# Both shared-expert halves ahead of the routed blocks, routed rows scattered by token and rank

**Profile.** One profiled execution on the slowest core, in us unless ns is written; L12 is line 12 of the kernel. 1 busy time (PEld: TensorE's weight loads), 2 busy tenths in 40 slices (PEclk: granted clock), 3 DMA queues, 4 the chain that ended last, 5 costly groups with the idle time before them and its releaser, 6 DMA issues.

```text
span 833.5 us, 11239 instructions
## 1 busy us (share of the span) xinstructions
PE 758.7 (91%) x3771; PEld 625.2 (75%) x3771; DVE 602.6 (72%) x1023; ACT 296.4 (36%) x863; POOL 284.5 (34%) x261
## 2 busy tenths in 40 slices
PE   3889999999999999999999999999979649899974
PEld 2777887888788788878878888887867437667753
DVE  6879887885988788688878868887986673233337
ACT  2633433432443443244344424433353212222220
POOL 3563234331623533162353316234132022333143
PEclk9989999999999999999999999999999869999997
DMA  8201021001101100210110011010093514356546
GB/s 343 95 32 52 1 77 51 2 1 75 50 0 75 50 0 0 75 50 0 75 49 2 0 75 50 0 40 1 23 383 134 192 49 147 104 163 165 139 142 199
DMA packets 21362, 65.89 MB, mean 79 GB/s; under 512 B 3171, under 2 KB 3299, under 8 KB 18902
## 3 DMA queue, kind: packets, MB, share of 16 engines
q1 hardware_dynamic: 17574, 53.20, 17.3%
q0 software_dynamic: 3760, 12.32, 5.8%
HBM read 53.19 MB, written 12.32 MB: 79 GB/s over the span
## 4 chain that ended last, share of the span: by engine, by line
PE 67%; DVE 22%; ACT 4%; issue 4%; DMA 2%; POOL 0%; DVEq 0%; ACTq 0%; POOLq 0%
PE bank_ps L552 16%; PE bank_ps L554 16%; PE bank_ps L553 16%; PE bank_ps L808 6%; PE bank_ps L663 4%; PE bank_ps L825 3%; PE bank_ps L671 3%; ACT sb_probs L955 2%; DVE sb_probs L1305 2%; DVE sb_rope_b L1276 2%; DVE sb_rope_b L1275 2%; DVE sb_rope_a L1274 2%; DVE sb_capped L1284 2%; PE bank_ps L794 2%; DMA sb_gather_x<-rows_scratch,sb_token_i 2%
## 5 line engine op out<-in xcount | busy, mean ns | idle before, releaser
L955 ACT ACTIVATE sb_probs<-sb_capped,sb_neg_max 128x128 f32<-128x128 f32 x256 | 99.8, 391 | 94.0 <-DVE sb_neg_max L1289 94.0
L1103 POOL TENSOR_TENSOR sb_q_t<-sb_rope_a,sb_rope_b 128x512 f32<-128x512 f32 x64 | 82.5, 1289 | 121.5 <-DVE sb_rope_b L1276 121.5
L552 PE MATMUL bank_ps<-sb_act_hi,sb_wq_lo 128*128 128x512 f32 x256 | 104.3, 407 | 4.7 <-DVE sb_rope_b L1276 4.7
L552 PE MATMUL bank_ps<-sb_wo_hi,sb_o_lo 128*128 128x512 f32 x256 | 101.5, 397 | 2.3 <-DVE sb_o_lo L1317 2.2
L554 PE MATMUL bank_ps<-sb_act_hi,sb_wq_hi 128*128 128x512 f32 x256 | 101.0, 394 | 0.0
L553 PE MATMUL bank_ps<-sb_act_lo,sb_wq_hi 128*128 128x512 f32 x256 | 100.4, 392 | 0.0
L554 PE MATMUL bank_ps<-sb_wo_hi,sb_o_hi 128*128 128x512 f32 x256 | 99.8, 390 | 0.0
L553 PE MATMUL bank_ps<-sb_wo_lo,sb_o_hi 128*128 128x512 f32 x256 | 99.7, 389 | 0.0
L963 ACT CAST sb_o_hi<-bank_ps 128x512 fp32r<-128x512 f32 x64 | 37.6, 588 | 116.5 <-PE bank_ps L554 116.5
L1070 POOL TENSOR_TENSOR sb_wq_lo<-sb_wq_raw,sb_wq_hi 128x512 fp32r<-128x512 f32 x32 | 41.4, 1294 | 102.3 <-ACT sb_wq_hi L884 102.3
L948 ACT CAST sb_probs_hi<-bank_ps 128x512 fp32r<-128x512 f32 x64 | 37.6, 588 | 98.2 <-PE bank_ps L671 98.2
(11 more groups left out here) (226 smaller groups left out, 1582.6 us busy)
## 6 DMA issues: line engine op xcount, KB each, us to landing
sb_wq_raw<-wq SPq DMA_DIRECT2D x8, 1024.0 KB, 4.8
sb_wo_raw<-wo SPq DMA_DIRECT2D x8, 1024.0 KB, 4.8
sb_res<-w SPq DMA_DIRECT2D x16, 512.0 KB, 7.0
y_scratch<-sb_routed_y SPq DMA_DIRECT2D x31, 256.0 KB, 2.0
sb_res<-w SPq DMA_DIRECT2D x16, 257.0 KB, 7.6
sb_wkv_raw<-wkv SPq DMA_DIRECT2D x8, 512.0 KB, 5.7
sb_acc<-x SPq DMA_DIRECT2D x2, 1024.0 KB, 8.9
rows_scratch<-sb_q_t SPq DMA_DIRECT2D x8, 256.0 KB, 6.1
```

What stands on the lines that cost most here:

```text
L552: pe.matmul(out_ap, st_lo, mv_hi, start=first, stop=False)
L955: ins = nc.scalar.activation(probs[:, s % 2, j, :], capped[:, s % 2, j, :], ACT.Exp, bias=neg_max[:, s % 2, j:j + 1], scale=1.0, accum_out ...
L1103: nc.gpsimd.tensor_tensor(dst, rope_a[:, part, :], rope_b[:, part, :], ALU.add).then_inc(roped, 1)
```

**Old kernel.**

| | us |
|---|---|
| time, median of three | 834.89 |
| the profiled execution's own time | 835.77 |
| its span | 833.5 |
| TensorE matmul busy over the span | 758.7 (91%) |
| VectorE busy | 602.6 (72%) |
| ScalarE busy | 296.4 (36%) |
| GpSimd busy | 284.5 (34%) |
| mean granted TensorE clock | 0.972 of full |
| share of the chain that ended last: TensorE, VectorE, DMA | 67%, 22%, 2% |
| store of a routed block (plain DMA), issue to landing | 2.0 |

**Computes.**

```python
x = x + attention(layernorm(x), ctx)             # 8 x 128 tokens, 512 wide
xt = layernorm(x).reshape(1024, 512)
scores = softmax(xt @ router_w + router_b) + router_bias
keep = the best 2 of 4 groups of experts         # 16 experts
idx = top_k(scores in keep, 2)
for e in range(16):                              # only gates of idx are not zero
    h = silu(xt @ w1[e] + b1[e]) * (xt @ w2[e] + b2[e])
    y += gate[:, e] * (h @ w3[e] + b3[e])
z = silu(xt @ sw1 + sb1) * (xt @ sw2 + sb2) @ sw3 + sb3   # shared, 256 wide: two halves of 128
out = x + y + z
```

**Modification.** Part 1 gets weight tiles of its own and is computed with part 0 ahead of the blocks. Both parts and the bias product add up in one PSUM bank per tile, so that `acc` takes one addition per tile. The place matmul finds for each block slot also the rank (first or second choice), and from token and rank a row of `y_scratch`; a block's output is scattered there by an indirect DMA from GpSimd, slots without a token to spare rows. After the last block sixteen plain DMAs bring the rows back in order. The buffers for fetched rows and for outputs are four each instead of two. The biases of the first two products come in one DMA of their own, and the last three experts' weights are loaded once the shared inner products are done.

```diff
-            for e in range(EARLY_RES, NE - 1):
+            for e in range(EARLY_RES, NEXT_RES):       # NEXT_RES is 13
                 load_res(e)
...
-            sp.wait_ge(logits_turned, 1)
-            load_res(NE - 1)
...
+            sp.wait_ge(h2_ready, 4)
+            sp.wait_ge(h_split, 4)
+            for e in range(NEXT_RES, NE):
+                load_res(e)
-            for i in range(NB):
-                sp.wait_ge(rt_y_copied, i + 1)
-                sp.dma_start(y_dram[i * P:(i + 1) * P, :], routed_y[:, i % 2, :]).then_inc(y_stored[i % 2], 16)
+            for n in range(YBUF):
+                sp.wait_ge(y_stored[n], 16 * len(range(n, NB, YBUF)))
+            sp.wait_ge(rt_out, NB)
             for b in range(B):
+                for k in range(TOP):
+                    first = (k * B + b) * P
+                    sp.dma_start(gather_y[:, k * B + b, :], y_dram[first:first + P, :]).then_inc(y_gathered[b], 16)
...
+                for part in range(2):                  # shared_out(b), before: one part a call
+                    product(dst, h_hi[h][:, part, tile_cols(b % TPH)], h_lo[h][:, part, tile_cols(b % TPH)],
+                            ew3_hi[part][:, :], ew3_lo[part][:, :], part == 0, False)
+                pe.matmul(dst, gates_t[h][:, tile_cols(b % TPH)], b3_split[0:BLOCKS, :], start=False, stop=True).then_inc(y_ready, 1)
...
             shared_inner(0, 0, 1)
+            shared_inner(1, 0, 0)
...
+            shared_inner(1, 0, 1)
             router(0)
             router(1)
             turn_logits()
...
+            shared_inner(0, 1, 0)
+            shared_inner(0, 1, 1)
+            shared_inner(1, 1, 0)
...
+            shared_inner(1, 1, 1)
...
+            for b in range(TPH):
+                shared_out(b)
             routed_turn(0)
+            for b in range(TPH, B):
+                shared_out(b)
             pe.wait_ge(experts_ready, 1)
...
-            for a in range(2):
-                shared_inner(1, 0, a)
-            pe.wait_ge(rt_h, NB)
-            for i in range(B):
-                ins = pe.transpose(bank[2 + i // TPH][0:NE + 1, tile_cols(i % TPH)], gates[:, i, 1:NX], ident[:, :])
-            ins.then_inc(gates_turned, 1)
-            for a in range(2):
-                shared_inner(1, 1, a)
-            pe.wait_ge(b3_split_done, 1)
-            for b in range(B):
-                shared_out(1, b)
...
+            def send_rows(i):
+                if i == 0:
+                    pool.wait_ge(rows_ready, 1)
+                pool.wait_ge(rt_y_copied, i + 1)
+                nc.gpsimd.indirect_dma_start(y_dram[:, :], bass.IndirectOffsetOnAxis(ap=row_i[:, i:i + 1], axis=0),
+                                             routed_y[:, i % YBUF, :], None).then_inc(y_stored[i % YBUF], 16)
...
             for i in range(NB):
-                if i == 10:
-                    shared_w(1)
-                if i == 12:
-                    shared_w3(1)
+                fetch_rows(i)
+                if i >= XBUF + 3:
+                    send_rows(i - XBUF - 3)
+            for i in range(NB - XBUF - 3, NB):
+                send_rows(i)
```

More of the change, by code:

```diff
@@ L45 @@
 NB = (TOP * T - NE) // P + NE
-CONSTS = 14
+CONSTS = 15
 BLOCKS_MAX = 32
@@ L59 @@
 HOTS_POOL = 3
+XBUF = 4
+YBUF = 4
+ROUND = float(3 << 22)
 EARLY, LATE = range(2)
@@ L188, in build @@
         rw_lo = little("rw_lo", [P, C, NE], F32R)
[L193 to L198, removed]
-        place_hot = at(52 * KB, "place_hot", [P, TOP * B, P], BF16)
[L201 to L205, removed]
+        gather_x = at(16 * KB, "gather_x", [P, XBUF, E])
+        routed_y = at(24 * KB, "routed_y", [P, YBUF, E])
+        turned_x = at(32 * KB, "turned_x", [P, 2, C, P])
+        routed_silu = at(36 * KB, "routed_silu", [P, 2, P])
+        routed_h = at(37 * KB, "routed_h", [P, 2, P])
+        routed_ht = at(38 * KB, "routed_ht", [P, 2, P])
+        gates_t = [at((48 + 2 * h) * KB, f"gates_t{h}", [BLOCKS, HALF], F32R) for h in range(2)]
+        place_hot = at(52 * KB, "place_hot", [P, TOP * B, P], BF16)
+        block_hot = at(56 * KB, "block_hot", [P, TOP * B, BLOCKS_MAX])
+        token_of = at(58 * KB, "token_of", [P, TOP * B, 3, BLOCKS_MAX], BF16)
+        b3_raw = at(62 * KB, "b3_raw", [BLOCKS, E])
+        h_hi = [at(first * KB, f"h_hi{h}", [P, 2, HALF], F32R) for h, first in enumerate((104, 88))]
+        h_lo = [at(first * KB, f"h_lo{h}", [P, 2, HALF], F32R) for h, first in enumerate((64, 92))]
         late = [68 * KB]
@@ L249, in build @@
         assert late[0] <= 80 * KB, late
[L251 to L265, removed]
+        ew_raw = [at(80 * KB, "ew_raw0", [P, 2, C, P]), at(200 * KB, "ew_raw1", [P, 2, C, P])]
+        ew3_raw = [at(84 * KB, "ew3_raw0", [P, E]), at(204 * KB, "ew3_raw1", [P, E])]
+        rw_sb = at(86 * KB, "rw_sb", [P, C, NE])
+        rb_sb = at(86 * KB + 256, "rb_sb", [P, NE])
+        rbias_sb = at(86 * KB + 320, "rbias_sb", [P, NE])
+        bias12 = at(86 * KB + 384, "bias12", [P, NX, 2])
+        ew_hi = [at(first * KB, f"ew_hi{part}", [P, 2, C, P], F32R) for part, first in enumerate((88, 188))]
+        ew_lo = [at(first * KB, f"ew_lo{part}", [P, 2, C, P], F32R) for part, first in enumerate((92, 192))]
+        ew3_hi = [at(first * KB, f"ew3_hi{part}", [P, E], F32R) for part, first in enumerate((96, 100))]
+        ew3_lo = [at(first * KB, f"ew3_lo{part}", [P, E], F32R) for part, first in enumerate((98, 102))]
+        silu_t = at(196 * KB, "silu_t", [P, 2, HALF])
+        logits_t = at(80 * KB, "logits_t", [NE, T])
+        RES = 2 * C * P + E
         res_at = 206 * KB - NE * RES * 4
@@ L358, in build @@
         order_ready = sem("order_ready")
[L359 to L362, removed]
+        ew_loaded = [sem(f"ew_loaded{part}") for part in range(2)]
+        ew3_loaded = [sem(f"ew3_loaded{part}") for part in range(2)]
+        bias12_loaded = sem("bias12_loaded")
         ew_hi_done = sem("ew_hi_done")
@@ L416, in turn_bank, with inner_bank, out_bank @@
                 return bank[4 + n % 4]
-            return bank[(0, 1, 2, 3, 2, 3, 4, 5)[n - 2 * B]]
+            return bank[n - 2 * B]
         def split_before(n):
             return n if n < STAGED[0] else n - len(STAGED)
-        def inner_bank(part, h, a):
-            return bank[(2 * h if part else 0) + a]
+        def inner_bank(part, a):
+            return bank[2 * part + a]
         def inner_before(part, h):
-            return part * 2 + h
-        def out_bank(part, b):
-            return bank[(4 if part else 2) + b % 4]
+            return h * 2 + part
+        def out_bank(b):
+            return bank[(4, 5, 2, 3)[b % 4]]
         def invert_std(engine, link, h):
@@ L605, in shared_inner @@
                         pe.wait_ge(ew_split, part * 2 + 2)
[L606 to L611, removed]
+                    else:
+                        pe.wait_ge(h_done, part + 1)
                 for c in range(C):
-                    ins = product(inner_bank(part, h, a)[:, :], ew_hi[:, a, c, :], ew_lo[:, a, c, :],
+                    ins = product(inner_bank(part, a)[:, :], ew_hi[part][:, a, c, :], ew_lo[part][:, a, c, :],
@@ L614, in shared_inner, with shared_out @@
                                   act_hi[:, c, half(h)], act_lo[:, c, half(h)], c == 0, c == C - 1)
                 ins.then_inc((h1_ready, h2_ready)[a], 1)
-            def shared_out(part, b):
+            def shared_out(b):
+                h = b // TPH
                 if b == 0:
-                    pe.wait_ge(ew3_split, part + 1)
+                    pe.wait_ge(ew3_split, 2)
+                    pe.wait_ge(gates_split, 2)
+                if b == 2:
+                    pe.wait_ge(h_done, 4)
@@ L621, in shared_out @@
                 if b % TPH == 0:
-                    pe.wait_ge(h_split, inner_before(part, b // TPH) + 1)
+                    pe.wait_ge(h_split, 2 * h + 2)
                 if b >= 4:
[L624 to L636, removed]
+                    pe.wait_ge(y_added, b - 3)
+                dst = out_bank(b)[:, :]
+                for part in range(2):
+                    product(dst, h_hi[h][:, part, tile_cols(b % TPH)], h_lo[h][:, part, tile_cols(b % TPH)],
+                            ew3_hi[part][:, :], ew3_lo[part][:, :], part == 0, False)
@@ L638, in router @@
+                if b == 0:
+                    pe.wait_ge(b3_split_done, 1)
+                pe.matmul(dst, gates_t[h][:, tile_cols(b % TPH)], b3_split[0:BLOCKS, :], start=False, stop=True).then_inc(y_ready, 1)
             def router(h):
+                pe.wait_ge(turned_split, split_before(2 * B + TPH + 1 if h == 0 else 3 * B))
                 for c in range(C):
-                    ins = product(bank[6 + h][0:NE, :], rw_hi[:, c, :], rw_lo[:, c, :], act_hi[:, c, half(h)],
+                    ins = product(bank[4 + h][0:NE, :], rw_hi[:, c, :], rw_lo[:, c, :], act_hi[:, c, half(h)],
@@ L770, in _ @@
             ins.then_inc(before_ready, 1)
-            pe.wait_ge(token_p_ready, 1)
```

(149 more changed lines are left out.)

163 lines of the change are left out of this document (69 added, 94 removed).

**Predicted.** The prediction took the blocks to be bound by TensorE at 3.25 us each; 7 us added at the start, less 8 in the blocks, less 12 or 13 in the tail, gave 821 us, 8 times in 10 between 814 and 829.

**After the run.** Faster: a run takes 2.2% less time than it did.

The changed kernel takes 816.57 us (median of four runs, 816.10 to 818.81), the kernel before 835.41 us beside it: a ratio of 0.9779, with a 95% interval of 0.9760 to 0.9797, so 18.8 us faster. The profiled execution took 816.7 us, with a span of 814.8 us.

The account below looks back on a forecast made before the run.

Parts of the forecast that it names:

- Blocks, 8 us less: In the 31 blocks: some 8 us of stalls from preparing part 1 go with that work ahead and four buffers.
- Tail, 26 us instead of 38: Behind the last block: copy, scatter about 4 us, transfers 18 us, additions and store about 4 us; 26 us instead of 38.
- Start, 7 us later: Ahead of the blocks: output products, VectorE's additions and the last weights add 7 us; first block near 693 us.
- The weights as bound: Before the first inner product: the last three experts' weights, 2.3 MB at about 346 GB/s, end 7 us behind the last shared half.
- The way to the other side: Start and blocks: first block 15 us late, shared DMA engines make a step 3.6 us instead of 3.25; time 840 us.

**Why the prediction was right in direction and range.**

The main cause of the 18.8 us is the tail behind the last block, 13.5 us shorter, and both halves of the change have a share in it. With the plain stores and the indirect gathers put back alone, the kernel took 825.37 us instead of 816.57, and the tail 31.9 us instead of 23.5: moving part 1 (the second half of the shared expert) out of the tail gave 5.1 us by itself (37.0 less 31.9), since the sixteen gathers then ended last, and the scatter by token and rank, with the plain fetches it allows, gave 8.3 us on top. The scatter with part 1 still in the tail was not run; the chain of the tail before goes through part 1's products and additions and holds no gather, so what it would have brought by itself is open. The blocks gave 8.2 us, and the work put ahead of them took 4.3 us back.

- **Blocks, 8 us less: right.** The prediction took the eight microseconds over 31 plain steps to be stalls from splitting part 1's weights (a rounded copy by ScalarE, the remainder by GpSimd) between blocks. The blocks went from 110.3 to 102.1 us. With that splitting put back among them, the blocks took 114.4 us with two fetch buffers and 102.2 us with four; with two buffers and no splitting, 102.1 us. So either measure was enough by itself, and they do not add. The prediction named both, moving the work and four buffers, as if both were needed.
- **Tail, 26 us instead of 38: mis-sized by little.** From the start of the last output product, as the prediction counts, it measured 24.6 instead of 38.1 (23.5 and 37.0 from its end). The scatter landed in 2.7 us where the sum had 4, and the last 14 us moved 371 GB/s where it had 346. The larger error was one of attribution: the prediction spoke of part 1's products, gate transposes and additions as what the tail loses, and treated the scatter as a cost. It did not price GpSimd's sixteen gathers, about 1.25 us apart, which are what the tail waits for once part 1 is gone. Sixteen plain fetches were issued in 8.2 us on SyncE, sixteen gathers took 20 us on GpSimd. The Trainium skill, "DMA: Bandwidth & Descriptors", section "Issuing engine by pattern", sends simple loads to SyncE and indirect ones to GpSimd, and calls the first path generally faster; the trace agrees with that.
- **Start, 7 us later: the mis-sized term.** This step failed in its size and in part in its bound. The first inner product of the blocks came at 689.3 us instead of the 693 us foreseen, 2.9 us later than before; measured from attention's last addition, 4.3 us. What was put ahead did cost about 7 us: from the place matmuls (the sixteen that find the token of each block slot) to the first inner product it is 16.7 us instead of 9.9, with 56 matmuls of shared outputs on TensorE where there had been 12. The first eight of them ran at 0.43 us, at a granted clock of 0.50 from 672 to 676 us, behind an idle wait of 4.0 us. What the prediction put at nothing is that all of this starts earlier: the place matmuls came 36.1 us behind attention's last addition instead of 38.6. Before, twelve output products of part 0 stood ahead of the router's second half, waited for VectorE until 649 us and ran at 0.43 us each; the change moves them behind the routing and lets VectorE turn the tiles first. The logits came 20.1 us behind attention's last addition before, and 16.2 after. That this reordering is the cause is read from the two traces and was not run alone; what was run is its rival, that part 1's products fill TensorE's idle time and so keep its clock up. With those products moved behind the router the logits came after 15.0 us, and the kernel took 816.84 us, so the rival is out.
- **The weights as bound: nearly.** The 7 us had been worked out from the last three experts' weights, loaded behind the shared halves. In the changed kernel they were issued from 677.1 us on and their traffic ended by 688.0, 10.9 us, with the first fetches beside it; TensorE's own products ended 1.2 us later and are what the first inner product waited for. With 68 of part 1's matmuls left out, TensorE waited 3.9 us at that place, until the traffic ended, and the kernel took 819.43 us: the weights stand right behind TensorE.

The sum was 7 less 8 less 12 or 13 us; measured, by the stretches of the profiles, it was 4.3 less 8.2 less 13.5, so 17.4, and 1.4 us by which attention happened to end earlier.

The way to the other side did not come: neither did the first block start 15 us late, nor did the steps grow. They are 3.25 us with 31 scatters among them as without; GpSimd's two issues in a step take 1.9 us.

**What to carry to other kernels.**

Where rows are written in one order and read back in another, put the indirection on the side that is spread over the loop, where the issuing engine has time, so that the side on the critical end can be plain transfers; here that was worth 8.8 us, once nothing else bound that end. A fetch queue that shares an engine with other work stalls when that work waits on a third engine: either more buffers or moving the work cures it, and one of them is enough. Before pricing work that moves onto a path, look for what ends beside it (here the weights): taking 68 matmuls off the path won nothing.

**What the runs showed of the hardware.**

The same GpSimd product (128x496) took 1.02 us before and 3.15 us after. In the timeline of the kernel after, it begins beside VectorE's one-hot comparison:

```profile
669.20 3.15 POOL L1210 TENSOR_TENSOR sb_token_of<-sb_block_hot,sb_tile_no 128x496 bf16<-128x496 f32 x1 [11.17 <-DVE sb_block_hot L1486]
...
669.17 2.29 DVE L1491 TENSOR_TENSOR sb_place_hot<-sb_in_block,sb_place_row 128x2048 bf16<-128x2048 f32 x1
```

In the kernel before a reduction and a small operation of VectorE ran beside it, and the comparison began only behind it:

```profile
672.79 1.02 POOL L1195 TENSOR_TENSOR sb_token_of<-sb_block_hot,sb_tile_no 128x496 bf16<-128x496 f32 x1 [29.89 <-DVE sb_block_hot L1471]
...
673.88 2.29 DVE L1476 TENSOR_TENSOR sb_place_hot<-sb_in_block,sb_place_row 128x2048 bf16<-128x2048 f32 x1
```

After, GpSimd's operation ended 0.89 us behind VectorE's (672.35 against 671.46), about its own length: it reads as if it had waited until VectorE was done. It took 3.15 us in all six kernels of the experiments as well. In the kernel before, GpSimd's operation was the first, ended at 673.81 us, and a small operation of VectorE beside it ended at 673.85 and took 0.51 us; after, where none of GpSimd's ran beside it, one of that size took 0.17 (the line before, then the line after):

```profile
673.34 0.51 DVE L1474 SCALAR_TENSOR_TENSOR sb_in_block<-sb_reached_n,sb_slots 128x16 f32<-128x16 f32 x1
...
668.97 0.17 DVE L1489 SCALAR_TENSOR_TENSOR sb_in_block<-sb_block_of,sb_slots 128x16 f32<-128x16 f32 x1
```

The Trainium skill, "SBUF — State Buffer", section "SBUF: two separate sides", says that these two engines share a pair of ports, held for a whole instruction by whichever starts first, on VectorE's side by an operation with two SBUF inputs against one of GpSimd that reads SBUF; both readings agree with that. No run took the overlap away. TensorE's place matmuls waited for this product (4.0 us idle). They also wait for VectorE's comparison, so by an estimate from the two ends the overlap costs the changed kernel at most 0.9 us of its chain.

A wait of TensorE for data costs more than its length. With part 1's matmuls left out, the 3.9 us wait was followed by an inner product of 3.78 us and one of 2.26, where the next took 1.89; the granted clock was 0.65 from 688 to 690 us and 0.50 from 690 to 692. With part 1's products moved behind the router it was 0.68 from 642 to 644 us and 0.50 from 644 to 646, behind 1.6 idle microseconds in the window from 640, and 0.96 in the next window, TensorE being busy from 642 us on. The Trainium skill, "TensorE: Matmul & The Clock Gate", section "What's actually happening", has the clock throttled by default and released by activity; both traces agree.
